# Projecting and normalising finished node tiles inside the edge loop of a graph network kernel

## The edit

A node tile is finished once every receiver window that reaches into it has been added. `COMPLETE` gives that number of windows for each tile, and `FINISH` the group beside which the tile is processed, at most one tile for each group; 47 of the 49 tiles get a group. In such a group TensorE transposes the tile's sums into `mlp_bank` between the two MLP layers, VectorE copies them out, TensorE projects them into the same bank after the second layer, and VectorE adds `x1` and takes the statistics. The square roots come in three batches, of 36, 8 and 5 tiles: two inside the loop, at groups 80 and 101, and one at the end. The rows are scaled inside the loop for the first two batches and stored from there. The sum with `x1` now goes to `y_low` and `y_high` in place of `x1`, since a further round of the loop would need `x1` again. Some steps of the path that runs only when edges fall outside their windows are changed as well (`ROUNDS` and GpSimd's block), and that path does not run with these inputs.

```diff
+COMPLETE = [sum(QUAD * int(START[w[0]]) < (n + 1) * P for w in WINDOWS) for n in range(NODE_TILES)]
+def added_by(hg):
+    return sum(int(w[-1]) < (hg - 1) * HALF for w in WINDOWS)
+def finish_groups():
+    groups = []
+    for n in range(NODE_TILES):
+        g = groups[-1] + 1 if groups else 1
+        while g <= NGROUP - 2 and added_by(2 * g - 1) < COMPLETE[n]:
+            g += 1
+        if g > NGROUP - 2:
+            break
+        groups.append(g)
+    return groups
+FINISH = finish_groups()
+TILE_AT = {g: n for n, g in enumerate(FINISH)}
+EARLY = len(FINISH)
+ROOT_AT = (80, NGROUP - 3)
+ROOT_END = [4 * (sum(g <= at - 2 for g in FINISH) // 4) for at in ROOT_AT]
+ROOTS = [range(a, b) for a, b in zip([0] + ROOT_END, ROOT_END + [NODE_TILES])]
+SCALE_AT = {2 * at + 3 + i: tiles[0] // 4 + i for at, tiles in zip(ROOT_AT, ROOTS)
+            for i in range(len(tiles) // 4)}
...
 def mlp1(g):                                   # TensorE
...
                         if g:
                             pe.wait_ge(e_h2, g)
+                        if g >= 3 and g - 3 in TILE_AT:
+                            pe.wait_ge(f_sum, TILE_AT[g - 3] + 1)
...
 def mlp2(g):
...
                         pe.wait_ge(e_h1, g + 1)
+                        if g >= 2 and g - 2 in TILE_AT:
+                            pe.wait_ge(f_copy, TILE_AT[g - 2] + 1)
...
+                    def turn_sums(n, bank):
+                        pe.wait_ge(e_acc, COMPLETE[n])
+                        for h in range(2):
+                            last = pe.transpose(bank[:, h * P:(h + 1) * P], acc[:, n, h * P:(h + 1) * P], ident[:])
+                        last.then_inc(f_turn, 1)
+                    def project(n, bank, place):
+                        pe.wait_ge(f_copy, n + 1)
+                        pe.matmul(bank[:, 0:P], sums_t[:, place, 0:P], w_out[:, 0:P], start=True, stop=False)
+                        pe.matmul(bank[:, 0:P], sums_t[:, place, P:MSG], w_out[:, P:MSG],
+                                  start=False, stop=True).then_inc(f_proj, 1)
+                    def turn_beside(g):
+                        if g not in TILE_AT:
+                            return
+                        pe.wait_ge(e_h1, min(g + 3, NGROUP))
...
+                        if TILE_AT[g]:
+                            pe.wait_ge(f_sum, TILE_AT[g])
+                        turn_sums(TILE_AT[g], mlp_bank)
+                    def project_beside(g):
+                        if g not in TILE_AT:
+                            return
+                        pe.wait_ge(e_h2, min(g + 3, NGROUP))
+                        project(TILE_AT[g], mlp_bank, 0)
...
                     for g in range(NGROUP):
                         mlp1(g + 2)
                         mlp3(2 * g + 2)
+                        turn_beside(g)
                         sum_receivers(2 * g - 1)
                         mlp2(g + 2)
                         mlp3(2 * g + 3)
+                        project_beside(g)
                         sum_receivers(2 * g)
                     sum_receivers(NHALF - 1)
+                    pe.wait_ge(e_scaled, 2 * NHALF)
+                    pe.wait_ge(f_sum, EARLY)
+                    for n in range(EARLY, NODE_TILES):
+                        turn_sums(n, banks[n - EARLY])
+                    for n in range(EARLY, NODE_TILES):
+                        project(n, banks[n - EARLY], n - EARLY)
...
                         silu2(g + 2)           # ScalarE, end of a group
+                        if g in ROOT_AT:
+                            roots(ROOT_AT.index(g))
+                    roots(len(ROOT_AT))
...
+                    def beside_first(g):       # VectorE
+                        if g in TILE_AT:
+                            copy_sums(TILE_AT[g], mlp_bank, 0)
+                        if g - 1 in TILE_AT:
+                            stats_of(TILE_AT[g - 1])
+                        if g - 1 in ROOT_AT:
+                            invert(ROOT_AT.index(g - 1))
+                    def beside_second(g):
+                        if g in TILE_AT:
+                            residual(TILE_AT[g], mlp_bank)
+                        if g - 1 in TILE_AT:
+                            moments_of(TILE_AT[g - 1])
...
                     for hg in range(NHALF):
                         messages(hg)
+                        if hg % 2:
+                            beside_second(hg // 2)
+                        else:
+                            beside_first(hg // 2)
+                        if hg in SCALE_AT:
+                            scale_rows(SCALE_AT[hg], 0 if SCALE_AT[hg] in [n // 4 for n in ROOTS[0]] else 1)
                         selections(hg + 1)
...
-        with nc.Block() as block:              # the final stage (turn, project, copies, normalise, root, stores)
...
```

More of the change, by code:

```diff
@@ L48 @@
 QUAD = 64
-ROUNDS = NODE_TILES
+ROUNDS = NODE_TILES + 1
 TURN = NODE_COLS
@@ L703, in residual @@
                             "p (a d) -> p a d", d=P), ALU.add).then_inc(s_sum, 1)
+                    view = w_out[3 * MUL:P, P:2 * P]
+                    dve.tensor_scalar(view, view, float(1 / np.sqrt(np.float32(3))), None, ALU.mult)
                     dve.wait_ge(s_count, 1)
@@ L766, in build @@
         wrap = sb("wrap", [P, EDGE_TILES])
+        late = NODE_TILES - EARLY
+        sums_t = sb("sums_t", [P, late, MSG])
+        y_low = shared[:, NODE_TILES * MSG:NODE_TILES * MSG + 36 * DIM].rearrange("p (n d) -> p n d", d=DIM)
+        y_high = sb("y_high", [P, NODE_TILES - 36, DIM])
         e_rel, e_turn = sem("e_rel"), sem("e_turn")
@@ L773, in build, with y_of @@
         e_side, e_free, e_next = (sem(n) for n in ("e_side", "e_free", "e_next"))
+        f_turn, f_copy, f_proj, f_sum, f_st, f_mom = (sem(n) for n in (
+            "f_turn", "f_copy", "f_proj", "f_sum", "f_st", "f_mom"))
+        f_sqrt, f_rstd, f_norm, f_out = (sem(n) for n in ("f_sqrt", "f_rstd", "f_norm", "f_out"))
         e_sems = [e_rel, e_turn, *e_feats, *e_gather, e_p1, e_h1, e_p2, e_h2, e_w, e_scaled,
-                  e_sel, e_msg, e_half, e_acc, e_side, e_free, e_next]
+                  e_sel, e_msg, e_half, e_acc, e_side, e_free, e_next,
+                  f_turn, f_copy, f_proj, f_sum, f_st, f_mom, f_sqrt, f_rstd, f_norm, f_out]
         mlp_bank, weight_bank, scaled_bank, acc_bank = banks[0], banks[1:3], banks[3:5], banks[5:7]
         slot_bank = banks[7][:, 0:P].rearrange("p (j n) -> p j n", j=1)
+        scale = float(1 / np.sqrt(np.float32(2 * MUL))) / 10.0
+        def y_of(low, high):
+            return y_low[:, low:high] if high <= 36 else y_high[:, low - 36:high - 36]
         rounds = nc.values_load(rounds_word[0:1, 0:1], min_val=1, max_val=ROUNDS)
@@ L788, in _ @@
                         sp.dma_start(feats[:, s % 2, :], t["attr8"][s]).then_inc(e_feats[s % 2], 16)
+                    for c, tiles in enumerate(FOURS):
+                        sp.wait_ge(f_norm, c + 1)
+                        low, high = tiles[0], tiles[-1] + 1
+                        if high < NODE_TILES:
+                            sp.dma_start(t["out"][low * P:high * P, :].rearrange("(a p) d -> p a d", p=P),
+                                         y_of(low, high)).then_inc(f_out, 16)
+                        else:
+                            sp.dma_start(t["out"][low * P:NODES, :],
+                                         y_high[0:LAST_ROWS, low - 36, :]).then_inc(f_out, 16)
                 @block.gpsimd
@@ L849, in sum_receivers @@
                         last.then_inc(e_half, 1)
+                    def turn_sums(n, bank):
[12 more added lines that the diff above has]
+                        pe.wait_ge(e_h1, min(g + 3, NGROUP))
+                        if g + 3 > NGROUP:
+                            pe.wait_ge(e_h2, NGROUP)
+                        if TILE_AT[g]:
[6 more added lines that the diff above has]
+                        project(TILE_AT[g], mlp_bank, 0)
                     for g in range(2):
@@ L894, in by_attributes, with roots @@
                         last.then_inc(e_scaled, 1)
+                    def roots(batch):
+                        tiles = slice(ROOTS[batch][0], ROOTS[batch][-1] + 1)
+                        act_e.wait_ge(f_mom, ROOTS[batch][-1] + 1)
+                        act_e.activation(rstd[:, tiles], moments[:, tiles, 1], ACT.Sqrt,
+                                         bias=eps[:]).then_inc(f_sqrt, 1)
                     for g in range(2):
@@ L952, in add_window, with copy_sums, residual, stats_of @@
                         last.then_inc(e_acc, 1)
+                    def copy_sums(n, bank, place):
+                        dve.wait_ge(f_turn, n + 1)
+                        dve.tensor_copy(sums_t[:, place], bank[:, 0:MSG]).then_inc(f_copy, 1)
+                    def residual(n, bank):
+                        dve.wait_ge(f_proj, n + 1)
+                        dve.scalar_tensor_tensor(y_of(n, n + 1)[:, 0], bank[:, 0:P], scale, x1[:, n, :],
```

(56 more changed lines are left out.)

## What the kernel has to compute

```python
h = silu(edge_feats @ A1 + b1); h = silu(h @ A2 + b2); tpw = h @ A3
w0, w1, w2, w3 = split(tpw, 4)
mji = concat([ss*y_s*w0, (vs . y_v)/R3*w3, ss*y_v*w1, vs*y_s*w2])   # one message of 256 numbers for each edge
message = segment_sum(mji, receiver) / 10
out_s = message[:, :64] @ W_out_s * inv2
out_v = einsum(message[:, 64:], W_out_v) * inv2
x = layernorm(x + concat([out_s, out_v]))
```

## Baseline

| | |
|---|---|
| time, median of 3 runs | 2774.41 us (2767.98 to 2794.66) |
| profiled execution, its own time | 2760.07 us |
| span of that execution | 2758.3 us |
| mean granted TensorE clock | 0.875 |
| PE busy | 2162.6 us (78%) |
| VectorE (DVE) busy | 1583.7 us (57%) |
| ScalarE (ACT) busy | 1516.5 us (55%) |
| GpSimd (POOL) busy | 1590.0 us (58%) |

### Its profile

How to read it: one execution, slowest core, us unless ns; L and a number is a source line. 1 busy time by engine, 2 the same in 40 slices (tenths; PEclk the granted TensorE clock), 3 DMA queues, 4 the chain that set the end, 5 groups by cost and what they waited for, 6 DMA issues and landing times. The chain is left out here.

```text
span 2758.3 us, 32773 instructions
## 1 busy us (share of the span) xinstructions
PE 2162.6 (78%) x10220; PEld 1654.9 (60%) x10220; DVE 1583.7 (57%) x3531; ACT 1516.5 (55%) x4753; POOL 1590.0 (58%) x1672
## 2 busy tenths in 40 slices
PE   6688888888888788888877776877777777778766
PEld 4476766776677677676645554555555555555545
DVE  4566656666666566656835554555555455555557
ACT  4455444444555454544556665666665666666662
POOL 5466656666656566666256655656665666656650
PEclk8899899999999899999978878888887888888889
DMA  6466666565655566566121111111111111111111
GB/s 235 146 194 176 193 192 197 167 173 169 172 167 167 167 173 178 166 178 171 50 62 49 46 40 46 46 42 47 47 43 44 47 43 48 47 45 43 45 41 47
DMA packets 118697, 299.96 MB, mean 109 GB/s; under 512 B 29058, under 2 KB 42604, under 8 KB 118524
## 3 DMA queue, kind: packets, MB, share of 16 engines
q0 software_dynamic: 90912, 263.36, 34.1%
q1 hardware_dynamic: 27612, 34.51, 3.7%
HBM read 278.50 MB, written 19.26 MB: 108 GB/s over the span
## 5 line engine op out<-in xcount | busy, mean ns | idle before, releaser
L797 POOL DMA_INDIRECT sender<-table,src_index x832 | 787.0, 946 | 545.5 <-issue 295.5
L290 POOL DMA_INDIRECT shared<-gates,seq_index x784 | 744.3, 949 | 482.8 <-issue 208.3
L892 ACT ACTIVATE bank<-bank,attr 128x64 f32<-128x64 f32 x3328 | 701.7, 360 | 1.2 <-issue 1.1
L469 ACT ACTIVATE bank<-bank,bias 128x512 f32<-128x512 f32 (+1 forms) x624 | 378.5, 634 | 494.4 <-PE bank L356 386.8
L346 PE MATMUL bank<-ident,shared 128*128 128x128 f32 x3136 | 467.1, 295 | 189.5 <-issue 96.4
L346 PEld LDWEIGHTS bank<-ident,shared 128*128 128x128 f32 x3136 | 403.9, 153 | 270.2 <-issue 119.7
L846 PE MATMUL bank<-msg,select 128*128 128x256 f32 x1664 | 508.3, 458 | 0.1
L928 DVE TENSOR_TENSOR side<-sender,bank 128x192 f32<-128x192 f32 x416 | 147.2, 354 | 619.5 <-ACT bank L892 439.9
L831 PEld LDWEIGHTS bank<-a,h 64*128 64x128 f32 x1664 | 239.0, 218 | 386.8 <-issue 256.2
L831 PE MATMUL bank<-a,h 64*128 64x128 f32 x1664 | 281.8, 318 | 194.1 <-ACT bank L892 138.9
L846 PEld LDWEIGHTS bank<-msg,select 128*128 128x128 f32 x1664 | 357.6, 226 | 83.8 <-issue 6.5
(11 more groups left out here) (106 smaller groups left out, 2374.5 us busy)
## 6 DMA issues: line engine op xcount, KB each, us to landing
sender<-table,src_index POOLq DMA_INDIRECT x832
gates<-shared SPq DMA_DIRECT2D x49, 256.0 KB
shared<-gates,seq_index POOLq DMA_INDIRECT x784
feats<-attr_in SPq DMA_DIRECT2D x13, 256.0 KB
x<-x_nodes_in SPq DMA_DIRECT2D x12, 256.0 KB
table<-up SPq DMA_DIRECT2D x12, 256.0 KB, 2.3
out<-x SPq DMA_DIRECT2D x12, 256.0 KB
shared<-x_t_in SPq DMA_DIRECT2D x3, 704.0 KB, 9.8
```

The costliest lines, as they stand in the source:

```text
L290: pool.indirect_dma_start(out=rows[:, k % SLOTS, j, :], out_offset=None, in_=t["gates"], in_offset=bass.IndirectOffsetOnAxis(ap=seq_index[ ...
L469: act_e.activation(candidate[:, k % 2, 0:width] if gate == 2 else values, values, ACT.Tanh if gate == 2 else ACT.Sigmoid, bias=bias2[:, ga ...
L797: pool.indirect_dma_start(out=sender[:, hg % 4, j, :], out_offset=None, in_=t["table"], in_offset=bass.IndirectOffsetOnAxis(ap=src_index[: ...
L892: last = act_e.activation(wy[:, j, :, k, :], w[:, 2 * i + j, :, min(k, 1), :], ACT.Copy, scale=attr[:, k, tile:tile + 1])
```

## Timing with the edit

Slower: a run takes 1.6% more time than it did.

The changed kernel takes 2826.52 us (median of 10 runs, 2812.27 to 2834.67), the kernel before 2784.27 us on the same chips (10 runs, 2761.46 to 2799.44). The ratio is 1.0161, with a 95% interval of 1.0127 to 1.0195: 42 us slower. The forecast was 2768 us, with a range up to 2812. Ratios leave out executions in a slower state, over 1.5% above the fastest of their kernel; only the kernel of experiment 7 had such, two of ten, and without them its median is 2791 us.

A forecast was written before the change was run, and what follows sets the result against it. The prediction took the edge loop to be bound by a ring of TensorE and ScalarE over the MLP bank, not one full engine. From 2774 us it took 45 off the end, added 35 for tiles and 4 for roots: 2768 us, range 2735 to 2812.

The forecast's parts named there:

- What is taken off the end: After the last added window: 58 us shrink to 13 us with 47 of 49 tiles finished early, 45 us saved.
- What the loop pays for a tile: In the edge loop: TensorE's 1.05 us of transposes and projection, partly hidden, cost 0.75 us a tile, 35 us.
- The waits on the shared bank: In the edge loop: the projection waits for the second silu, delaying the receivers' sum by half a microsecond.
- VectorE's share: In the edge loop: VectorE's added 1.5 us a tile mostly falls into its idle time.
- The pauses: At the loop's silus: a late second silu counted as half a microsecond; TensorE's waits after a silu hide most of a projection.
- a ring: The edge loop: TensorE and ScalarE hand the MLP bank to and fro, so no one full engine sets its pace.
- The strongest way to a slower kernel: In the edge loop: nothing hides, 47 tiles at 2 us cost 94 us, giving 2825 us; chance of slower 0.21.
- The early roots and the scalings: In the edge loop: two early roots reload tables twice each, with what the scalings delay, 4 us.

The follow-up runs named there:

- experiment 7: The changed kernel with an own PSUM bank for the node tiles and VectorE's and TensorE's steps placed later, all gathers running: 2798.49 us, ratio 1.0023 to the kernel before.

## Review

### Why the prediction was wrong

The main cause of the result, as far as it is shown, is that the change ties VectorE to TensorE's pauses. VectorE takes its instructions in order, and now it waits for TensorE twice for each finished node tile. While the gathers run, TensorE's results reach the other engines up to 10 us late. The loop lost about 90 us by this and by what stays open, against 48 us saved at the end.

- The waits: VectorE was idle for 387 us in front of the two new steps. 101 us of that came after TensorE's matmul had ended. In the rest TensorE had not got there, mostly because it stood behind silus that began late themselves. Most of this idle time had stood elsewhere before; VectorE's idle time in the loop grew by 63 us.
- The place of the steps: with a PSUM bank of their own and each step placed later the kernel took 2798 us (ratio 1.0023), with the same bank and the steps in their old places 2842 us (1.0164). By the ratios that is about 39 us.
- The gathers: without them no silu began late, and the changed kernel is faster than the kernel before, 2295 against 2310 us.
- The rest of the loop's loss, about half, has no shown cause.

The steps of the prediction:

- **What is taken off the end.** The prediction took 45 us off the end, with 47 of 49 tiles finished early and 13 us left. Measured are 47.8 us and 10.3 us. This step held, with one part unneeded: no table load stands in the end's chain.
- **What the loop pays for a tile: the step that failed.** The prediction charged 0.75 us a tile, 35 us in all, mostly TensorE's 1.05 us of transposes and projection, less what hides. In the profiled executions the groups with a tile grew by 2.23 us, 103 us in all; by the medians it is about 90 us. And the term was the wrong one. The transposes and projections were busy for 1.7 us a tile, but with both cut to one tiny matmul each and every wait kept, the kernel took 2823 us, hardly less than the 2827 us with them.
- **The waits on the shared bank.** The prediction saw a wait of the projection for the second silu, half a microsecond. With a PSUM bank of its own and none of the four waits on the MLP bank the kernel took 2842 us, no faster; that kernel also issued its gathers more slowly, by 27 us in all, which is too little to hide the gain if these waits were the cost. With the projection moved behind the receivers' sum, which takes that wait off the sum, it took 2880 us, since VectorE then waited longer.
- **VectorE's share.** The prediction said that its 1.5 us a tile mostly fall into idle time, and so put them at nothing. It did not ask what the added steps wait for. VectorE was 57% busy, but in the kernel before it hardly ever waited for a fresh result of TensorE (11 us in the loop) and ran beside TensorE's pauses. The new copy and sum tie it to them, and behind them in its program stand the selections and messages of the next groups. With the same operations placed later in its program, and a bank of their own, the kernel took 2798 us against 2842. Whether VectorE's own 42 us of added busy time cost something besides was not tried.
- **The pauses.** The profile before showed a silu with 5.58 us of idle time that ended by "remote", and 177 and 161 us of that in all before the two silus. The prediction used such a row only for a half microsecond and did not ask what held them. By the starts, 333 us of the kernel before are such delays. An unexplained wait of that size on a ring is a condition that each new exchange meets.
- **The strongest way to a slower kernel** was put at 2825 us, close to the measured 2827. It got there with TensorE's work at the loop's clock and half a microsecond of waiting, and the runs with tiny matmuls and with a bank of their own show that these are not its parts. The closeness is luck.
- **The early roots and the scalings**, 4 us, were not tried alone. The trace has three table loads of 1.28 us for them, where the prediction counted four: after the root at group 101 no silu followed.

What stays open: with later steps the time comes back to that of the kernel before (1.0023) and not under it, though the end saves 48 us and without gathers the whole change gains 15 us. The groups took 13.1 us in place of 12.5, of both kinds. Two things that come with that kernel were not tried alone. Its selections read both inputs from SBUF, beside which the gathers' issues take longer, 38 us in all; the kernel before with this alone would tell. And VectorE has 48 us more busy time in the loop. Nor is it shown how the gathers hold TensorE's updates back, only that they come in bunches while gathers run and not without them.

### What to carry to other kernels

Work that fits into an engine's idle time can still cost more than it saves when it brings a new wait for another engine into the middle of a program: look at what stands behind the new wait, and at how late the awaited engine's updates come in the trace, not at busy shares. Give such a step slack, by placing the consumer a stage after the producer. And before adding exchanges to a loop, explain its longest pauses: here 333 us stood in front of the silus, more than any stage that the change could move. Where an experiment needs a second change to be possible, as the selections' other source here, run that one alone too.

### What the runs showed of the hardware

- TensorE's semaphore updates came late while GpSimd's indirect gathers ran, by up to 14 us in the kernel with a bank of its own for the node tiles, and then in a bunch and in order. In the kernel before, 108 of the 208 silus began over 0.6 us late behind TensorE, 333 us in all. Behind ScalarE it was 15 of the 208 third layers, by up to 2.5 us, and none of the 208 receivers' sums or of ScalarE's scalings began over 0.1 us late behind VectorE.
- Without the gathers no silu began late, and the kernel before fell from 2785 to 2310 us, with ScalarE busy for 95% of the loop. DMA was no more than 18% busy in the loop before, so the bandwidth of the DMA engines was not used up, and GpSimd issued the gathers at 1.25 us each, 10 us for a group of 12.5 us.
- The issue of a gather took 1.11 us on average beside a selection that reads both its inputs from SBUF, and 0.95 us beside one that reads one of them from PSUM; the selections themselves took 0.67 to 0.68 us either way.
- Update records are lost from the trace while gathers run: in the kernel before one in five of TensorE's and two in five of VectorE's were missing, and nearly none without gathers.
- The granted TensorE clock follows the pauses. In these windows of the kernel with a bank of its own for the node tiles (us, busy us of PE, PEld, DVE, ACT and POOL, PEclk, DMA share, GB/s) it was full while TensorE had work, and fell to 0.50, the lower of the two levels, 1.2 of 2.4 GHz, once TensorE stood idle; it was still there when the work went on:

```profile
2082.00:2084.00 2.00, 2.00 (x10) 1.50 (x10) 0.18 (x1) 0.00 (x0) 1.39 (x3) 1.00 0.16 43
2084.00:2088.00 4.00, 0.06 (x1) 0.00 (x0) 0.00 (x0) 0.00 (x0) 3.09 (x4) 0.84 0.21 49
2088.00:2092.00 4.00, 0.00 (x0) 0.00 (x0) 0.00 (x0) 0.00 (x0) 1.55 (x2) 0.50 0.20 49
2092.00:2096.00 4.00, 2.08 (x2) 0.50 (x2) 2.14 (x6) 3.19 (x15) 0.00 (x0) 0.50 0.00 0
```

  Without gathers the clock was 1.00 from 1500 to 2200 us, against 0.83 in the kernel before, so a part of the 475 us may be the clock's; how much was not tried.
